# A two-stage convolution kernel: blocks of two channels, with four PSUM banks for each channel's z and result

## The chip, the cores and the metric

One core of a Trainium2 chip runs the whole kernel. The time is device microseconds of one execution, from three runs of the kernel; one further execution was profiled. Engines are TensorE (PE; PEld is its weight load), VectorE (DVE), ScalarE (ACT) and SyncE (SP), which issues all transfers.

## The reference, cut to what matters

```python
hx = _implicit_filter(z, Xw1, Xb1, Xw2, Xb2, Xw3, Xb3, Xwo, Xfreq, t, deltas)
hy = _implicit_filter(z, Yw1, Yb1, Yw2, Yb2, Yw3, Yb3, Ywo, Yfreq, t, deltas)
k = jnp.einsum('ijk,imk->ijmk', hx, hy)[0]
k = jnp.transpose(k, (2, 0, 1))
fft_size = 2 * L
k_f = jnp.fft.rfft2(k, s=(fft_size, fft_size)) / fft_size
u_f = jnp.fft.rfft2(x.astype(jnp.float32), s=(fft_size, fft_size))
y = jnp.fft.irfft2(u_f * k_f, s=(fft_size, fft_size))[..., :L, :L]
out = y + x * bias[:, None, None]
```

x is [4 images, 64 channels, 256, 256] in float32. Each channel has its own filter, and that filter is an outer product of a row filter hx and a column filter hy, which small networks make. So the two-dimensional convolution of a channel is two one-dimensional causal ones, and each of these is a product with a triangular Toeplitz matrix of the filter's taps.

## The kernel before, in words

At the start the two networks run (line 242 on TensorE) and the filters go to DRAM reversed (`filters_reversed`). A transfer that reads them back with steps [1, 1] makes a Toeplitz matrix of them in SBUF (`t_stage`, lines 158 to 166).

Then 64 channels run, in 16 rounds of TURN = 4; the last round stands apart from the loop. For each channel TensorE has two stages. **Stage 1** (lines 251 to 285) multiplies along one axis: for each of the four images, a tile of 32 partitions of x and of the taps, four such tiles side by side in the array. That is a group of four matmuls, 38 groups in all: 12 of t_hi with x_hi or x_lo, 6 of t_lo, 20 of t_raw with x_raw in plain float32. Their results, z, fill four banks of PSUM. **Stage 2** (lines 287 to 302) multiplies z by the second Toeplitz matrix with the whole 128x128 array: 18 matmuls of 512 columns in two halves q, into four other banks.

The products are split: a float32 value is hi + lo in a rounded format. ScalarE makes the hi parts (`split_t`, `split_x`, and `evacuate`, which writes z_hi), DVE the lo parts by subtraction (`split_t`, `split_x`, `split_z`). DVE also finishes the result: `finish_y` (line 429) adds bias times x (`x_side`) to the product and writes `y_out`. SP stores y_out and loads x_raw, x_side and t_stage one round ahead; all transfers stand in one queue in the order in which SP issues them.

Every engine's order is written out by hand, with semaphores between them. In PSUM, `psz` holds z of every channel (only channel 0's lies in psy) and `psy` holds every result. TensorE alternates, stage 1 of channel c + 1, then stage 2 of channel c:

```python
for c in range(TURN):
    if not last or c + 1 < TURN:
        stage1(i, c + 1)
    else:
        pe.wait_ge(z_lo_done, 2 * PAIRS // TURN * (TURN * i + c + 1))
    stage2(i, c)
```

Stage 1 waits until the z before it has been split by DVE (line 270), stage 2 until y_out of the channel before it has been made from the same half of psy (line 299). The buffers x_raw, t_stage, t_hi, t_lo and t_raw are four deep, x_hi, x_lo, z_hi and z_lo two, y_out and x_side eight halves.

## Time and profile before

| what | value |
|---|---|
| median of three runs | 597.22 us (596.68 to 597.37) |
| the profiled execution | 597.41 us, its span 595.2 us |
| PE busy | 582.3 us, 98% of the span, 10950 matmul instructions |
| PEld busy | 504.8 us, 85% |
| DVE busy | 432.0 us, 73% |
| ACT busy | 241.9 us, 41% |
| moved | 219.11 MB, mean 368 GB/s over the span |
| TensorE's granted clock | 0.994 of full speed on the mean |

The span runs from the first to the last instruction; the execution's time has 2.2 us more around it. A matmul's end is modelled, since matmuls are pipelined, so that a busy PE says little of its pace. What counts is the distance between the starts of successive matmuls, which the order of time shows.

### The profile page before, as it was taken

What the parts mean: (1) busy time and instruction counts of PE and PEld (TensorE: products, weight loads), DVE (VectorE), ACT (ScalarE), POOL (GpSimd) and SP (SyncE); (2) the same over time, 40 slices, a digit from 0 to 9 for tenths busy, and PEclk for the clock granted to TensorE, in tenths of its full rate; (3) what the DMA queues carried; (4) which work ended last, traced back from release to release, by engine and by line L of the source; (5) the groups of instructions that cost most, each with busy time, mean ns of one, the idle gap of its engine ahead of it and who ended that gap; (6) DMA issues with size and microseconds to landing.
All of it is one profiled execution on the core that took longest, in us unless ns stands there. A gap on an engine that the chain in (4) does not pass through costs nothing.

```text
span 595.2 us, 26236 instructions
## 1 busy us (share of the span) xinstructions
PE 582.3 (98%) x10950; PEld 504.8 (85%) x10951; DVE 432.0 (73%) x670; ACT 241.9 (41%) x456; POOL 0.2 (0%) x4
## 2 busy tenths in 40 slices
PE   8699999999999999999999999999999999999997
PEld 3598888888898888888888888889888888888885
DVE  6268678778778777777877877877877777787775
ACT  3243434434443443533443443444344354344331
POOL 0000000000000000000000000000000000000000
PEclk9899999999999999999999999999999999999999
DMA  5699999999999999999999999999999999999964
GB/s 190 224 364 382 393 373 391 390 383 385 380 391 384 397 375 392 395 379 373 396 388 387 388 385 389 386 389 382 386 389 391 390 394 387 376 396 391 373 244 177
DMA packets 68639, 219.11 MB, mean 368 GB/s; under 512 B 10513, under 2 KB 27665, under 8 KB 60433
## 3 DMA queue, kind: packets, MB, share of 16 engines
q1 hardware_dynamic: 68624, 218.90, 97.1%
q8 instruction: 11, 0.18, 0.1%
q14 instruction: 4, 0.02, 0.0%
HBM read 151.56 MB, written 67.31 MB: 368 GB/s over the span
## 4 chain that ended last, share of the span: by engine, by line
PE 94%; DVE 2%; DMA 1%; SPq 1%; issue 1%; ACT 0%; DVEq 0%
PE psz L255 48%; PE psy L293 17%; PE psy L294 15%; PE psy L295 15%; DMA t_stage<-filters_reversed 1%; DVE z_lo L417 1%; SPq L162 1%; PE psy L228 1%; DVE y_out L429 0%; DMA filters_reversed<-grow 0%; DVE turns L383 0%; DVE rest L389 0%; DVE whole L386 0%; ACT z_hi L341 0%; PE psz L242 0%
## 5 line engine op out<-in xcount | busy, mean ns | idle before, releaser
L417 DVE TENSOR_TENSOR z_lo<-psz,z_hi 128x512 fp32r<-128x512 f32 x252 | 156.5, 684 | 137.5 <-ACT z_hi L341 137.5
L341 ACT CAST z_hi<-psz 128x512 fp32r<-128x512 f32 x252 | 129.5, 601 | 183.3 <-PE psz L255 183.3
L429 DVE SCALAR_TENSOR_TENSOR y_out<-x_side,bias_bc,psy 128x512 f32<-128x512 f32 x256 | 173.9, 741 | 1.0 <-PE psy L295 1.0
L293 PE MATMUL psy<-z_hi,t_hi 128*128 128x512 f32 x384 | 156.2, 407 | 0.8 <-issue 0.5
L255 PE MATMUL psz<-t_raw,x_raw 32*128 32x32 f32 (+4 forms) x5040 | 154.5, 273 | 0.9 <-issue 0.9
L255 PEld LDWEIGHTS psz<-t_raw,x_raw 32*128 32x128 f32 x5040 | 153.1, 188 | 1.0 <-issue 1.0
L295 PE MATMUL psy<-z_lo,t_hi 128*128 128x512 f32 x384 | 150.6, 392 | 0.0
L294 PE MATMUL psy<-z_hi,t_lo 128*128 128x512 f32 x384 | 150.5, 392 | 0.0
L255 PE MATMUL psz<-t_hi,x_hi 32*128 32x256 f32 x1512 | 94.6, 286 | 3.2 <-DVE z_lo L417 3.2
L335 ACT CAST x_hi<-x_raw 128x768 fp32r<-128x768 f32 x64 | 53.4, 835 | 102.6 <-DMA x_raw<-x_dram 102.6
L255 PEld LDWEIGHTS psz<-t_hi,x_hi 32*128 32x128 f32 x1512 | 73.0, 185 | 25.2 <-issue 21.9
L255 PE MATMUL psz<-t_hi,x_lo 32*128 32x256 f32 x1512 | 87.6, 271 | 0.0
L293 PEld LDWEIGHTS psy<-z_hi,t_hi 128*128 128x128 f32 x384 | 72.0, 188 | 17.7 <-issue 1.6
L295 PEld LDWEIGHTS psy<-z_lo,t_hi 128*128 128x128 f32 x384 | 72.0, 188 | 15.2
L294 PEld LDWEIGHTS psy<-z_hi,t_lo 128*128 128x128 f32 x384 | 72.1, 188 | 13.8
L255 PEld LDWEIGHTS psz<-t_hi,x_lo 32*128 32x128 f32 x1512 | 73.1, 186 | 0.0
L410 DVE TENSOR_TENSOR x_lo<-x_raw,x_hi 128x768 fp32r<-128x768 f32 x64 | 61.0, 953 | 3.4 <-ACT x_hi L335 3.0
L329 ACT CAST t_hi<-t_stage 128x512 fp32r<-128x512 f32 x63 | 39.3, 623 | 40.4 <-DMA t_stage<-filters_reversed 39.3
L255 PE MATMUL psz<-t_lo,x_hi 32*128 32x256 f32 x1512 | 53.7, 274 | 0.0
L255 PEld LDWEIGHTS psz<-t_lo,x_hi 32*128 32x128 f32 x1512 | 48.5, 188 | 0.0
L404 DVE TENSOR_TENSOR t_lo<-t_stage,t_hi 128x512 fp32r<-128x512 f32 x63 | 43.1, 685 | 5.8 <-ACT t_hi L329 5.8
L330 ACT COPY t_raw<-t_stage 128x160 f32<-128x160 f32 x63 | 20.3, 322 | 0.0
(34 smaller groups left out, 55.0 us busy)
## 6 DMA issues: line engine op xcount, KB each, us to landing
x_raw<-x_dram SPq DMA_DIRECT2D x64, 1024.0 KB, 12.3
x_side<-x_turned_dram SPq DMA_DIRECT2D x128, 512.0 KB, 11.8
out_dram<-y_out SPq DMA_DIRECT2D x128, 512.0 KB, 11.0
t_stage<-filters_reversed SPq DMA_DIRECT2D x256, 32.0 KB, 6.9
t_stage<-filters_reversed SPq DMA_DIRECT2D x64, 128.0 KB, 10.2
nets<-networks SPq DMA_DIRECT2D x2, 194.0 KB, 2.5
decay_sb<-decay SPq DMA_DIRECT2D x1, 128.0 KB, 3.2
filters_reversed<-grow SPq DMA_DIRECT2D x4, 32.0 KB, 1.9
```

The source lines that it names most:

```text
L255: mm = pe.matmul(bank[:, g // 2, g % 2, jc, 0:n], x_part[rows, u, jc * P:jc * P + P], t_part[rows, at + TILE * u:S + at], start=start, sto ...
L293: pe.matmul(ps, hi, z_hi[:, s, q, h, :, :], start=start, stop=False)
L294: pe.matmul(ps, lo, z_hi[:, s, q, h, :, :], start=False, stop=False)
L295: return pe.matmul(ps, hi, z_lo[:, s, q, h, :, :], start=False, stop=stop)
L329: nc.scalar.copy(t_hi[:, k, :, :], t_stage[:, k, :, :]).then_inc(t_hi_done, 1)
L330: nc.scalar.copy(t_raw[:, k, :], t_stage[:, k, 0, SPLIT * TILE:S]).then_inc(t_raw_done, 1)
L335: nc.scalar.copy(x_hi[:, c % 2, :, :], x_raw[:, k, 0:SPLIT, :]).then_inc(x_hi_done, 1)
L341: nc.scalar.copy(z_hi[:, c % 2, q, :, a, :], bank[:, q, a, :, :]).then_inc(z_hi_done, 1)
L404: nc.vector.tensor_tensor(t_lo[:, k, :, :], t_stage[:, k, :, :], t_hi[:, k, :, :].bitcast(F32), ALU.subtract).then_inc(t_split, 1)
L410: nc.vector.tensor_tensor(x_lo[:, s, :, :], x_raw[:, k, 0:SPLIT, :], x_hi[:, s, :, :].bitcast(F32), ALU.subtract).then_inc(x_split, 1)
L417: nc.vector.tensor_tensor(z_lo[:, c % 2, q, :, a, :], bank[:, q, a, :, :], z_hi[:, c % 2, q, :, a, :].bitcast(F32), ALU.subtract).then_inc ...
L429: nc.vector.scalar_tensor_tensor(out=y_out[:, q, h, :, :], in0=x_side[:, q, h, :, :], scalar=scale, in1=psy[:, s, h, :, :], op0=ALU.mult, ...
```

## The change

Channels now go in blocks of two. TensorE runs stage 1 of both channels of a block, then stage 2 of both. Even channels have the four banks of psy, odd ones those of psz: z is written there, and stage 2 writes its result over it, half by half, once DVE has split that half. So stage 1 waits until y_out of the channel two before it is finished (all four pieces), and stage 2 waits for z_lo of its own half. DVE and ScalarE do the same work in another order, and SP issues both channels' loads, x first, ahead of the block's four stores.

```diff
--- before.py
+++ after.py
@@ -132,6 +132,8 @@
         y_product = sem("y_product")
         y_done = sem("y_done")
 
+
+        banks = (psy, psz)
         halves = [slice(0, ORDER), slice(ORDER, P)]
 
         def layer_product(l, f):
@@ -200,17 +202,18 @@
                 load_side(0, q)
 
             def iteration(i, last):
-                for c in range(TURN):
-                    if not last:
-
-                        sp.wait_ge(t_split, TURN * i + c + 1)
-                        sp.wait_ge(z_product, TURN * i + c + 1)
-                        sp.wait_ge(t_raw_done, TURN * i + c + 1)
-                        load_t_x(i + 1, c, t_landed[c])
-                        load_t_y(i + 1, c)
-                        load_x(i + 1, c)
-                    for q in (2 * c, 2 * c + 1):
-                        sp.wait_ge(y_done, 2 * PAIRS * i + 2 * q + 6)
+                for block in range(0, TURN, 2):
+                    for c in (block, block + 1):
+                        if not last:
+
+                            sp.wait_ge(t_split, TURN * i + c + 1)
+                            sp.wait_ge(z_product, TURN * i + c + 1)
+                            sp.wait_ge(t_raw_done, TURN * i + c + 1)
+                            load_x(i + 1, c)
+                            load_t_x(i + 1, c, t_landed[c])
+                            load_t_y(i + 1, c)
+                    for q in range(2 * block, 2 * block + 4):
+                        sp.wait_ge(y_done, 2 * PAIRS * i + 2 * q + 10)
                         store_y(i, q)
                         if not last:
                             load_side(i + 1, q)
@@ -258,7 +261,7 @@
 
             def stage1(i, c, first=False):
                 k, s = c % TURN, c % 2
-                bank = psy if first else psz
+                bank = banks[s]
                 hi, lo, raw = x_hi[:, s], x_lo[:, s], x_raw[:, k]
                 pe.wait_ge(x_split, TURN * i + c + 1)
                 if first:
@@ -267,7 +270,7 @@
                     pe.wait_ge(t_split, TURN * i + c + 1)
                     pe.wait_ge(t_raw_done, TURN * i + c + 1)
 
-                    pe.wait_ge(z_lo_done, 2 * PAIRS // TURN * (TURN * i + c))
+                    pe.wait_ge(y_done, 4 * (TURN * i + c) + 4)
                 for jc in range(2):
                     for u in range(SPLIT):
                         for_images(bank, jc, u, hi, t_hi[:, k, 0, :], 0, jc == 0 and u == 0, False)
@@ -287,6 +290,7 @@
             def stage2(i, c):
                 k, s = c % TURN, c % 2
                 far, near = slice(0, H), slice(H, S)
+                bank = banks[s]
 
                 def terms(ps, q, taps, h, start, stop):
                     hi, lo = t_hi[:, k, 1, taps], t_lo[:, k, 1, taps]
@@ -296,20 +300,20 @@
 
                 for q in range(2):
 
-                    pe.wait_ge(y_done, 4 * (TURN * i + c) + 2 * q + 2)
-                    terms(psy[:, q, 0, :, :], q, near, 0, True, True).then_inc(y_product, 1)
-                    terms(psy[:, q, 1, :, :], q, far, 0, True, False)
-                    terms(psy[:, q, 1, :, :], q, near, 1, False, True).then_inc(y_product, 1)
+                    pe.wait_ge(z_lo_done, 4 * (TURN * i + c) + 2 * q + 2)
+                    terms(bank[:, q, 0, :, :], q, near, 0, True, True).then_inc(y_product, 1)
+                    terms(bank[:, q, 1, :, :], q, far, 0, True, False)
+                    terms(bank[:, q, 1, :, :], q, near, 1, False, True).then_inc(y_product, 1)
 
             stage1(0, 0, first=True)
 
             def iteration(i, last):
-                for c in range(TURN):
-                    if not last or c + 1 < TURN:
-                        stage1(i, c + 1)
-                    else:
-                        pe.wait_ge(z_lo_done, 2 * PAIRS // TURN * (TURN * i + c + 1))
+                for c in range(0, TURN, 2):
+                    stage1(i, c + 1)
                     stage2(i, c)
+                    stage2(i, c + 1)
+                    if not last or c + 2 < TURN:
+                        stage1(i, c + 2)
 
             with pe.Fori(0, ITERS - 1) as i:
                 iteration(i, False)
@@ -334,7 +338,8 @@
                 act.wait_ge(x_landed[k], 16 * (i + c // TURN + 1))
                 nc.scalar.copy(x_hi[:, c % 2, :, :], x_raw[:, k, 0:SPLIT, :]).then_inc(x_hi_done, 1)
 
-            def evacuate(i, c, bank):
+            def evacuate(i, c):
+                bank = banks[c % 2]
                 act.wait_ge(z_product, TURN * i + c + 1)
                 for q in range(2):
                     for a in range(2):
@@ -348,15 +353,13 @@
             act.wait_ge(t_landed[0], 16)
             nc.scalar.copy(t_hi[:, 0, 1, :], t_stage[:, 0, 1, :]).then_inc(t_hi_done, 1)
             split_t(0, 1)
-            evacuate(0, 0, psy)
 
             def iteration(i, last):
                 for c in range(TURN):
+                    evacuate(i, c)
                     if not last or c + 2 < TURN:
                         split_t(i, c + 2)
                         split_x(i, c + 2)
-                    if not last or c + 1 < TURN:
-                        evacuate(i, c + 1, psz)
 
             with act.Fori(0, ITERS - 1) as i:
                 iteration(i, False)
@@ -368,7 +371,7 @@
             for q in range(PAIRS):
                 dve.sem_inc(y_stored[q], 16)
 
-            dve.sem_inc(y_done, 4)
+            dve.sem_inc(y_done, 8)
             for f in range(2):
                 dve.wait_ge(nets_landed[f], 16)
                 nc.vector.tensor_scalar(rate[:, f:f + 1], cols[f][:, LAYERS:LAYERS + 1], 1.0 / TWO_PI, None,
@@ -410,7 +413,8 @@
                 nc.vector.tensor_tensor(x_lo[:, s, :, :], x_raw[:, k, 0:SPLIT, :],
                                         x_hi[:, s, :, :].bitcast(F32), ALU.subtract).then_inc(x_split, 1)
 
-            def split_z(i, c, bank):
+            def split_z(i, c):
+                bank = banks[c % 2]
                 for q in range(2):
                     for a in range(2):
                         dve.wait_ge(z_hi_done, 4 * (TURN * i + c) + 2 * q + a + 1)
@@ -427,7 +431,7 @@
                     for h in range(2):
                         dve.wait_ge(y_product, 2 * PAIRS * i + 2 * q + h + 1)
                         nc.vector.scalar_tensor_tensor(out=y_out[:, q, h, :, :], in0=x_side[:, q, h, :, :],
-                                                       scalar=scale, in1=psy[:, s, h, :, :],
+                                                       scalar=scale, in1=banks[c % 2][:, s, h, :, :],
                                                        op0=ALU.mult, op1=ALU.add).then_inc(y_done, 1)
 
             split_x(0, 0)
@@ -439,16 +443,20 @@
             nc.vector.tensor_tensor(t_lo[:, 0, 1, :], t_stage[:, 0, 1, :], t_hi[:, 0, 1, :].bitcast(F32),
                                     ALU.subtract).then_inc(t_split, 1)
             split_t(0, 1)
-            split_z(0, 0, psy)
 
             def iteration(i, last):
-                for c in range(TURN):
-                    if not last or c + 2 < TURN:
+                for c in range(0, TURN, 2):
+                    more = not last or c + 2 < TURN
+                    split_z(i, c)
+                    if more:
                         split_t(i, c + 2)
                         split_x(i, c + 2)
-                    if not last or c + 1 < TURN:
-                        split_z(i, c + 1, psz)
+                    split_z(i, c + 1)
                     finish_y(i, c)
+                    finish_y(i, c + 1)
+                    if more:
+                        split_t(i, c + 3)
+                        split_x(i, c + 3)
 
             with dve.Fori(0, ITERS - 1) as i:
                 iteration(i, False)
```

Three places in the orders. Names are those above; ISA and REGISTER_ALU rows set registers or carry waits.

TensorE before, where stage 2 of one channel ends and stage 1 of the one after the next begins:

```order
L293 MATMUL psy<-z_hi,t_hi 128x512
L294 MATMUL psy<-z_hi,t_lo 128x512
L295 MATMUL psy<-z_lo,t_hi 128x512
L263 REGISTER_ALU
L270 REGISTER_ALU [waits t_raw_done,t_split,x_split]
L255 MATMUL psz<-t_hi,x_hi 128x256 [waits z_lo_done]
L255 MATMUL psz<-t_hi,x_hi 128x256 x3
L255 MATMUL psz<-t_hi,x_lo 128x256 x4
```

TensorE now, between the two stages 2 of a block:

```order
L297 MATMUL psy<-z_hi,t_hi 128x512
L298 MATMUL psy<-z_hi,t_lo 128x512
L299 MATMUL psy<-z_lo,t_hi 128x512
L303 REGISTER_ALU
L297 MATMUL psz<-z_hi,t_hi 128x512 [waits z_lo_done]
L298 MATMUL psz<-z_hi,t_lo 128x512
L299 MATMUL psz<-z_lo,t_hi 128x512
```

and between its two stages 1:

```order
L258 MATMUL psy<-t_raw,x_raw 128x64 x4
L258 MATMUL psy<-t_raw,x_raw 128x32 x4
L266 REGISTER_ALU
L273 ISA [waits t_raw_done,t_split,x_split]
L258 MATMUL psz<-t_hi,x_hi 128x256 [waits y_done]
L258 MATMUL psz<-t_hi,x_hi 128x256 x3
L258 MATMUL psz<-t_hi,x_lo 128x256 x4
```

Stage 2 is now followed by another stage 2, into the other four banks, and stage 1 by another stage 1; at both places a wait remains.

DVE now, behind the even channel's y_out (psy), up to the next lo parts:

```order
L432 REGISTER_ALU [waits side_landed2,y_stored2]
L433 REGISTER_ALU [waits y_product]
L433 SCALAR_TENSOR_TENSOR y_out<-x_side,bias_bc,psz 128x512
L432 REGISTER_ALU
L433 SCALAR_TENSOR_TENSOR y_out<-x_side,bias_bc,psz 128x512 [waits y_product]
L432 REGISTER_ALU [waits side_landed3,y_stored3]
L433 SCALAR_TENSOR_TENSOR y_out<-x_side,bias_bc,psz 128x512 [waits y_product]
L432 REGISTER_ALU
L433 SCALAR_TENSOR_TENSOR y_out<-x_side,bias_bc,psz 128x512 [waits y_product]
L406 REGISTER_ALU
L407 TENSOR_TENSOR t_lo<-t_stage,t_hi 128x512 [waits t_hi_done]
L413 TENSOR_TENSOR x_lo<-x_raw,x_hi 128x768 [waits x_hi_done]
```

Before, one t_lo and x_lo stood behind each channel's y_out, followed by the next z_lo; now both channels' y_out stand together.

SP before, the loads of a channel and its first store:

```order
L162 ISA [waits t_raw_done,z_product,t_split]
L162 DMA t_stage<-filters_reversed 32x256 x4
L166 ISA
L166 DMA t_stage<-filters_reversed 128x256
L146 ISA
L146 DMA x_raw<-x_dram 128x2048
L213 ISA
L156 ISA [waits y_done]
L156 DMA out_dram<-y_out 128x1024
L151 DMA x_side<-x_turned_dram 128x1024
```

SP now, the loads of a block's two channels:

```order
L148 ISA [waits t_raw_done,z_product,t_split]
L148 DMA x_raw<-x_dram 128x2048
L164 ISA
L164 DMA t_stage<-filters_reversed 32x256 x4
L168 ISA
L168 DMA t_stage<-filters_reversed 128x256
L209 REGISTER_ALU
L148 ISA [waits t_raw_done,z_product,t_split]
L148 DMA x_raw<-x_dram 128x2048
L164 ISA
L164 DMA t_stage<-filters_reversed 32x256 x4
L168 ISA
```

Before, a channel's loads stood between the stores of two channels, with x last; now x is first, and the second channel's loads come before any store of the block.

## Rows read from the trace of the kernel before

**Rows 1.** GB/s that the DMA engines moved, the page's 40 slices of the span.

```profile
GB/s 190 224 364 382 393 373 391 390 383 385 380 391 384 397 375 392 395 379 373 396 388 387 388 385 389 386 389 382 386 389 391 390 394 387 376 396 391 373 244 177
```

**Rows 2.** The chain of waits in order of time: start us, us, what.

```profile
66.70 4.50 PE psz L255 x128
569.06 4.50 PE psz L255 x127
```

**Rows 3.** DVE in order of time, one channel: start us, us, what, idle before.

```profile
309.86 2.48 DVE L417 TENSOR_TENSOR z_lo<-psz,z_hi 128x512 fp32r<-128x512 f32 x4 [2.17 <-ACT z_hi L341]
312.26 2.71 DVE L429 SCALAR_TENSOR_TENSOR y_out<-x_side,bias_bc,psy 128x512 f32<-128x512 f32 x4
314.89 0.69 DVE L404 TENSOR_TENSOR t_lo<-t_stage,t_hi 128x512 fp32r<-128x512 f32 x1
315.49 0.95 DVE L410 TENSOR_TENSOR x_lo<-x_raw,x_hi 128x768 fp32r<-128x768 f32 x1
```

**Rows 4.** ScalarE's wait (total, times, longest us); x_raw's DMA issues, last number landing.

```profile
ACT x_hi L335 <- DMA x_raw<-x_dram: 102.6, 61, 2.1
...
x_raw<-x_dram SPq DMA_DIRECT2D x64, 1024.0 KB, 12.3
```

**Rows 5.** TensorE in order of time, the middle of a stage 2.

```profile
302.23 0.39 PE L295 MATMUL psy<-z_lo,t_hi 128*128 128x512 f32 x1
302.46 0.39 PE L293 MATMUL psy<-z_hi,t_hi 128*128 128x512 f32 x1
```

**Rows 6.** TensorE in order of time, from stage 1 to stage 2.

```profile
300.07 0.28 PE L255 MATMUL psz<-t_raw,x_raw 32*128 32x32 f32 x4
300.27 0.50 PE L293 MATMUL psy<-z_hi,t_hi 128*128 128x512 f32 x1
300.61 0.40 PE L294 MATMUL psy<-z_hi,t_lo 128*128 128x512 f32 x1
```

**Rows 7.** TensorE in order of time, the t_lo and t_raw groups of a stage 1.

```profile
306.04 0.84 PE L255 MATMUL psz<-t_lo,x_hi 32*128 32x256 f32 x24
306.72 2.43 PE L255 MATMUL psz<-t_raw,x_raw 32*128 32x160 f32 x80
309.08 0.50 PE L293 MATMUL psy<-z_hi,t_hi 128*128 128x512 f32 x1
```

**Rows 8.** TensorE in order of time, from stage 2 to stage 1.

```profile
304.27 0.39 PE L295 MATMUL psy<-z_lo,t_hi 128*128 128x512 f32 x1
304.59 0.39 PE L255 MATMUL psz<-t_hi,x_hi 32*128 32x256 f32 x4
304.81 0.28 PE L255 MATMUL psz<-t_hi,x_lo 32*128 32x256 f32 x4
```

**Rows 9.** TensorE's sequencer, line 314: min/median/max ns, first and last start us.

```profile
L314 PEldq COMPARE_BRANCH  x15: 76/208/251, 62.4 to 556.0; - x15
```

**Rows 10.** TensorE in order of time, at the start and at the end.

```profile
27.82 0.40 PE L255 MATMUL psz<-t_hi,x_hi 32*128 32x256 f32 x4 [3.22 <-DVE z_lo L417]
...
51.57 0.50 PE L293 MATMUL psy<-z_hi,t_hi 128*128 128x512 f32 x1
...
587.01 0.47 PE L293 MATMUL psy<-z_hi,t_hi 128*128 128x512 f32 x1 [0.33 <-DVE y_out L429]
```

**Rows 11.** DVE in order of time, at the start.

```profile
24.47 0.69 DVE L404 TENSOR_TENSOR t_lo<-t_stage,t_hi 128x512 fp32r<-128x512 f32 x1 [1.50 <-ACT t_hi L329]
```

**Rows 12.** ScalarE in order of time, at the start.

```profile
31.39 0.62 ACT L329 CAST t_hi<-t_stage 128x512 fp32r<-128x512 f32 x1 [4.68 <-DMA t_stage<-filters_reversed]
...
32.14 0.83 ACT L335 CAST x_hi<-x_raw 128x768 fp32r<-128x768 f32 x1
```

**Rows 13.** ScalarE in order of time, mid-run, and channel 63's x_hi.

```profile
309.24 2.06 ACT L341 CAST z_hi<-psz 128x512 fp32r<-128x512 f32 x4 [2.54 <-PE psz L255]
...
569.37 0.84 ACT L335 CAST x_hi<-x_raw 128x768 fp32r<-128x768 f32 x1 [1.61 <-DMA x_raw<-x_dram]
```

**Rows 14.** One window: busy us by engine, TensorE's clock, DMA share, GB/s.

```profile
66.60:560.20 493.60, 493.60 (x9525) 434.26 (x9524) 370.39 (x561) 209.00 (x392) 0.00 (x0) 1.00 1.02 386
```


## The prediction

> **What bounds the kernel now.** I read the page's busy times first, then the chain of waits, then the order of time on each engine. TensorE is busy for 98% of the span (the table above), and in the chain its stage 1 begins at 66.70 us and, 57 channels later, at 569.06 us [rows 2]: (569.06 - 66.70) / 57 = 8.813 us a channel, with no idle time inside. TensorE alone sets the pace there. DVE works 6.8 us of the 8.8: four z_lo in 2.48, four y_out in 2.71, t_lo 0.69 and x_lo 0.95 [rows 3]; ScalarE less, though it waits 61 times, 102.6 us together, for x to land [rows 4]. No wait of theirs reaches TensorE after the start.
>
> What is to be gained is inside TensorE's stream. In stage 2, matmuls follow each other at 0.23 us, also where the second half begins, which has a wait of its own (302.23 to 302.46) [rows 5]. From the last group of stage 1 to the first matmul of stage 2 it is 0.20 us (300.07 to 300.27), and from there to the second 0.34 (to 300.61) [rows 6]. Twenty groups of t_raw take from 306.72 to 309.08, where stage 2 starts, and the last ones some 0.10 each [rows 7]. So a change from stage 1 to stage 2 costs (0.20 - 0.10) + (0.34 - 0.23) = 0.21 us. Back again: 304.27 to 304.59 is 0.32 where 0.23 is normal, and 304.59 to 304.81 is 0.22 where groups follow at 0.11 [rows 8, 7]: 0.20 us. One round is 0.41 us of each 8.81. I call one such change a turn.
>
> What a turn is made of decides the forecast. Two things differ at it: the tile form (four 32x128 tiles against one 128x128), and that a new stage with its waits begins. The Trainium skill, TensorEngine Tiling (Array Packing), section Key Properties, says that changing the tiling mode drains the engine, while another tile of the same mode does not. By it the new borders between equal stages cost nothing; had the stage's beginning been the cause, they would cost a turn each and the sum below would lose its main term. The trace has half of the answer: the wait in the middle of stage 2 costs nothing [rows 5], so for stage 2 a wait is not the cause. For stage 1 no row shows two in a row; a change of data type inside it, from t_lo to t_raw, costs nothing (the six t_lo groups up to it take 306.72 - 306.04 = 0.68, or 0.11 each) [rows 7].
>
> **The change part by part.** The sum is made against the profiled execution: 597.4 us, its span 595.2 and 2.2 around it; the median of the runs shown is 597.22, 0.2 less.
>
> Turns. From channel 4 on there are 60 stages 1. Before, each has a turn on both sides, 120. Now they stand in 30 pairs, with 60 turns. Saved: 60 x 0.205 = 12.3 us. The new stage-1-to-stage-1 borders (31) I price at 0, after the nearest rows, [rows 5, 7]; the upper bound is a whole turn each, 31 x 0.2 = 6.2 us, the lower is 0, since matmuls at their normal spacing can't be undercut. Every second of these borders, 15, also holds the loop's branch, 208 ns on the sequencer [rows 9], then register work and waits. It used to lie under stage 2; now only queued stage-1 matmuls cover it. Between 0 and 15 x 0.2 = 3 us; I take 0, and keep 3 for the range.
>
> The first channels. Now stage 1 of channel 1 waits for all z_lo of channel 0: TensorE is idle 3.22 us until 27.82, so it stopped at 24.60 [rows 10]. With a bank set per channel this wait is gone. Next is t_lo of channel 1, which ends at 24.47 + 0.69 = 25.2 [rows 11]. So stage 1 of channel 1 runs 25.2 to 29.7 and stage 2 of channel 0 to 34.0. Then something is late: ScalarE has t and x of channel 2 ahead of z_hi of channel 1, and t lands at 31.39, so x_hi ends at 32.97 [rows 12]; x_lo (0.95) ends at 33.9, and two z_lo (1.2) at 35.2. Stage 2 of channel 1 starts there, and with 4.2, 4.5 and 4.5 us for it and stages 1 of channels 2 and 3 these are done at 48.4. Before, the same work ended at 51.57 [rows 10]: 3.2 us saved. y_out of channel 0 ends at 36.4 + 2.7 = 39.1, just ahead of stage 1 of channel 2 at 39.4.
>
> The end. Stage 2 of channel 63 waits 0.33 us for y_out to free its bank [rows 10]; with a bank set of its own it does not. From its start the last products, y_out and store follow as before. Saved: 0.3 us.
>
> The new waits in steady state cost nothing if this holds. A block takes 2 x 8.81 - 0.41 = 17.2 us; put 0 where stage 1 of the odd channel starts; stage 2 of the even one starts at 4.4, of the odd one at 8.6, the next stage 1 at 12.8. ScalarE starts z_hi 0.2 and DVE z_lo 0.8 us after a stage 1 ends (309.08; 309.24; 309.86) [rows 3, 13]. Even z_lo: 0.8 to 3.2, wanted at 4.4. t_lo and x_lo: to 4.8. Odd z_lo: 5.2 to 7.6, wanted at 8.6. Even y_out: 7.6 to 10.2, wanted by the next stage 1 at 12.8. Odd y_out: to 13.8, since its last product comes at 12.8, wanted at 17.2. Then t_lo and x_lo to 15.4, wanted at 17.2. The least margin is 1.0 us; DVE's work per block is unchanged.
>
> Loads. SP now sends x before t and both channels' loads before the block's four stores. It used to reach a channel's loads only after the store of the channel before. x of a channel now leaves at the block's start or 4.4 us into it, and ScalarE wants it one block and some 3 us later: 20 us, where x takes 12.3 to land [rows 4]. ScalarE's wait of 1.7 us for x should vanish; as it hides beside TensorE, it brings nothing. The stores wait behind 4 us more of loads; y_out has eight buffers, one round of four channels, so that costs nothing either.
>
> Sum: 597.4 - 12.3 - 3.2 - 0.3 = **581.6 us**.
>
> **The rivals.** A change under 0.2% (1.2 us) is about what a measurement of this kernel can't tell from none.
>
> A: the DMA engines become the bound. From 66.6 to 560.2 us they are fully busy (1.02) at 386 GB/s [rows 14], and x takes 12.3 us to land though 1 MB alone would need far less: the queue is never empty. The forecast asks for 386 x 8.81 / 8.61 = 395 GB/s. If 386 is all there is, the queue grows, which 8 us of margin takes up for long, and the last x decides. It landed at 569.37 [rows 13]; ahead of it there are now a store of 1 MB and side loads of 1 MB less, 5.4 us, so 564.0; x_hi and x_lo 1.8, two stages 8.6, and from the start of the last stage 2 to the end 595.2 - 587.0 = 8.2 [rows 10]: 582.6 of span, 584.8 us. For it: the full queue. Against: slices with 395 to 397 GB/s [rows 1].
>
> B: a turn belongs to the beginning of stage 1, not to the tile form. Then 31 borders cost 0.2 us: 587.8; with the loop's branch on top, 591.
>
> C: the change doesn't do what it says, since the turns come back as waits of the same size, z_lo or y_out being later than I drew: 597 less the start, 594, or no change. Against it stand margins of 1 us or more.
>
> D, slower: the transfers, bunched (two x and t, then four stores and four side loads in one go), run at a lower rate than now. The place is x_raw's landing ahead of x_hi; the price is 545 us times the loss of rate. From 584.8 it reaches 597.4 at 386 x 545 / (545 + 12.6) = 377 GB/s. The lowest slice in the middle has 373 [rows 1]; if that became the mean, it would be 584.8 + 19 = 604 us. Against: single slices are low, their neighbours high, and the bytes are the same. The Trainium skill, DMA: Bandwidth & Descriptors, section Specifications, has about 358 GB/s from HBM for a core. By it the 219 MB would need 612 us; the trace's 386 exceeds it, so here the measurement decides.
>
> **How the numbers follow.** The forecast within 3 us: 0.57. A: 0.13. B: 0.13. C: 0.07, of which 0.04 within 0.2% of now. D: 0.08. Other small mishaps that keep half of the gain: 0.02. So faster by over 0.2% is 0.88, within it 0.05, slower 0.07 (D less what of it ends near now). The range: 578.5 below (a start that gains 6 rather than 3 us), 591 above, which takes in A, B and the branch.
>
> **What would show it.** In the profile after: stage 1 of every second channel 17.2 us apart; 0.10 us from the last t_raw group of one stage 1 to the next; at a turn still 0.32 and 0.22; stage 1 of channel 1 at about 25.2, stage 2 of channel 2 at about 48.4; ScalarE's wait for x gone; 395 GB/s or so. Wrong would be: TensorE idle until z_lo or y_out in each block (C), 0.2 us extra at equal stages' borders (B), x landing later and later until x_hi waits again (A), or that with a rate under 386 (D).

## The result, and the profile after

| | before | after |
|---|---|---|
| median of the runs side by side | 596.95 us (595.24 to 597.37, 4 runs) | 589.0 us (588.08 to 591.59, 4 runs) |
| ratio, 95% interval | | 0.9879 (0.9842 to 0.9916) |
| the profiled execution, its span | 597.4, 595.2 us | 589.1, 587.1 us |
| stage 2 of channel 2 starts | 51.57 us | 54.77 us |
| from there to the end of the span | 543.7 us | 532.3 us |

The change gained 8 us where 15.6 were forecast. The last two lines say where the rest is: the steady part gained 11.4 us, the start lost 3.2. They come from one profiled execution each, and the start of one execution is not exact: e_thin below, whose loads differ only from the second round on, had 57.36, and e_bthin, its counterpart of the kernel before, 53.38. That pair shows the loss too, 4.0 us. The ratios here and below compare fast executions with fast ones; two slow ones of e_body's ten are left out of its numbers.

**The steady part.** TensorE in order of time, at the four kinds of border (start us, us, what). They answer to [rows 5 to 8].

```profile
308.08 2.43 PE L258 MATMUL psy<-t_raw,x_raw 32*128 32x160 f32 x80
310.47 0.39 PE L258 MATMUL psz<-t_hi,x_hi 32*128 32x256 f32 x4
310.69 0.29 PE L258 MATMUL psz<-t_hi,x_lo 32*128 32x256 f32 x4
...
314.97 0.50 PE L297 MATMUL psy<-z_hi,t_hi 128*128 128x512 f32 x1
315.31 0.40 PE L298 MATMUL psy<-z_hi,t_lo 128*128 128x512 f32 x1
...
318.95 0.39 PE L299 MATMUL psy<-z_lo,t_hi 128*128 128x512 f32 x1
319.18 0.39 PE L297 MATMUL psz<-z_hi,t_hi 128*128 128x512 f32 x1
...
323.03 0.39 PE L299 MATMUL psz<-z_lo,t_hi 128*128 128x512 f32 x1
323.35 0.39 PE L258 MATMUL psy<-t_hi,x_hi 32*128 32x256 f32 x4
323.57 0.28 PE L258 MATMUL psy<-t_hi,x_lo 32*128 32x256 f32 x4
...
324.12 0.31 PE L258 MATMUL psy<-t_hi,x_hi 32*128 32x256 f32 x4
324.26 0.28 PE L258 MATMUL psy<-t_hi,x_lo 32*128 32x256 f32 x4
...
325.49 2.43 PE L258 MATMUL psy<-t_raw,x_raw 32*128 32x160 f32 x80
327.75 0.36 PE L258 MATMUL psz<-t_hi,x_hi 32*128 32x256 f32 x4
327.96 0.28 PE L258 MATMUL psz<-t_hi,x_lo 32*128 32x256 f32 x4
...
332.23 0.50 PE L297 MATMUL psy<-z_hi,t_hi 128*128 128x512 f32 x1
```

Between two stages 2 it is 0.23 us (318.95 to 319.18), the normal spacing: this border is free. Between two stages 1, the twenty t_raw groups take 2.26 us up to the next stage (325.49 to 327.75), and 2.39 us (308.08 to 310.47) in every second block, where the loop's branch lies. Before, they took 2.36 and a tenth of that was the turn, so up to the next stage this border is free, and the branch costs 0.13 to 0.15. Behind the border it is not quite free: the first group of the new stage 1 takes 0.21 (327.75 to 327.96), where the same form in the middle of a stage takes 0.14 (324.12 to 324.26). These 0.07 us come at the beginning of every stage 1, also behind a turn (323.35 to 323.57). The turns that are left cost what they did: 0.34 behind the first matmul of stage 2 (314.97 to 315.31), 0.32 and 0.22 going back (323.03, 323.35, 323.57). Stage 2 of the even channel starts 314.97 to 332.23 = 17.26 us apart, and 17.41 us over a branch: 17.33 on the mean, where 17.2 was forecast. Two channels before took 17.62, so a block without a branch saves 0.36 us, not 0.41.

Most of a turn thus belongs to the tile form, as forecast; 0.07 of it belongs to the beginning of stage 1. The Trainium skill, TensorEngine Tiling (Array Packing), section Key Properties, lets only a change of the tiling mode drain the engine; the 0.23 between two stages 2 and the 2.26 up to the next stage 1 agree with it. What the 0.07 are made of, no run shows.

The waits: engine and line, for what; total us, times, longest. No wait of TensorE for z_lo or y_out is among them. Even z_lo starts 0.74 us after its stage 1 (311.21 against 310.47), as drawn.

```profile
ACT z_hi L346 <- PE psy L258: 290.1, 32, 9.4
...
DVE y_out L433 <- PE psz L299: 19.9, 33, 0.6
...
PE psz L258 <- issue: 4.1, 2, 2.7
```

ScalarE's wait for x, 102.6 us before [rows 4], has come down to 0.5 (last number of the group's row), though x takes 14.5 us to land and not 12.3 (the row of its DMA issues):

```profile
L339 ACT CAST x_hi<-x_raw 128x768 fp32r<-128x768 f32 x64 | 55.1, 861 | 0.5 <-DMA x_raw<-x_dram 0.5
...
x_raw<-x_dram SPq DMA_DIRECT2D x64, 1024.0 KB, 14.5
```

**The start.** TensorE in order of time again.

```profile
24.88 0.39 PE L258 MATMUL psz<-t_hi,x_hi 32*128 32x256 f32 x4 [0.53 <-DVE t_lo L407]
...
27.01 1.85 PE L258 MATMUL psz<-t_raw,x_raw 32*128 32x160 f32 x54
31.57 1.53 PE L258 MATMUL psz<-t_raw,x_raw 32*128 32x128 f32 x26 [2.71 <-issue]
33.03 0.80 PE L297 MATMUL psy<-z_hi,t_hi 128*128 128x512 f32 x1
...
34.48 0.63 PE L297 MATMUL psy<-z_hi,t_hi 128*128 128x512 f32 x1
34.91 0.63 PE L298 MATMUL psy<-z_hi,t_lo 128*128 128x512 f32 x1
...
39.95 0.40 PE L297 MATMUL psz<-z_hi,t_hi 128*128 128x512 f32 x1
...
49.65 0.27 PE L258 MATMUL psz<-t_hi,x_lo 32*128 32x224 f32 x1
51.31 0.38 PE L258 MATMUL psz<-t_hi,x_lo 32*128 32x224 f32 x3 [1.40 <-issue]
...
54.77 0.50 PE L297 MATMUL psy<-z_hi,t_hi 128*128 128x512 f32 x1
```

Stage 1 of channel 1 starts at 24.88, as forecast (25.2). Then TensorE stops inside it for 2.71 us, with "issue" as the releaser: no operand was late. Windows show its clock after that: the columns are busy us with instruction counts of PE, PEld, DVE, ACT and POOL, then the clock, the DMA share and GB/s.

```profile
25.00:29.00 4.00, 3.86 (x126) 3.67 (x126) 2.48 (x4) 1.47 (x3) 0.00 (x0) 1.00 0.92 324
32.10:38.70 6.60, 6.60 (x31) 5.33 (x28) 5.19 (x9) 3.00 (x6) 0.00 (x0) 0.50 1.03 356
39.50:43.50 4.00, 4.00 (x19) 3.32 (x18) 2.79 (x4) 0.27 (x1) 0.00 (x0) 1.00 1.04 392
66.60:560.20 493.60, 493.52 (x9724) 443.28 (x9721) 377.78 (x570) 203.38 (x405) 0.00 (x0) 1.00 1.03 393
```

From 32 to 39 us the granted clock is 0.50, the 1.2 GHz level, and stage 2 of channel 0 goes at 0.43 us a matmul (34.48 to 34.91), not 0.23. A second stop, 1.40 us, comes at 49.65.

What stops TensorE shows in the DMA view. Beside the queue of the data stands a second one; for the window 29.2 to 30.3 us its row is

```profile
q8 instruction: 1, 0.02, 5.3%
```

and between 30.3 and 32 us, or between 70 and 550 us, this queue has none. Such a transfer brings 16,384 bytes of instructions. This one landed at 30.2, and TensorE resumed at 31.57. The Trainium skill, Runtime: NRT & Kernel Launch, section Instruction fetch mechanics, has instructions fetched in blocks of 16 KiB, which are 256 instructions, the next while the present one runs, and the crossing mostly hidden. In the loop that agrees, and more: from 70 to 550 us this queue fetches no block at all. In the first pass it does not: 2.7 us in the open.

### The profile page after: what moved, and what is told of

It reads as the page before. It is cut to its first block, busy times and chain, and to the rows that moved or that the text cites. A ratio compares the mean times of both kernels' runs of the same rounds, so it can differ in the third digit from the quotient of the medians.

```text
span 587.1 us, 26191 instructions
## 1 busy us (share of the span) xinstructions
PE 574.5 (98%) x10951; PEld 507.3 (86%) x10951; DVE 433.9 (74%) x670; ACT 229.3 (39%) x456; POOL 0.2 (0%) x4
## 4 chain that ended last, share of the span: by engine, by line
PE 95%; DVE 1%; DMA 1%; issue 1%; SPq 1%; ACT 0%; DVEq 0%
PE psz L258 24%; PE psy L258 24%; PE psy L297 9%; PE psy L298 8%; PE psy L299 8%; PE psz L298 7%; PE psz L297 7%; PE psz L299 7%; DMA t_stage<-filters_reversed 1%; SPq L164 1%; PE psy L231 0%; DVE turns L386 0%; DMA filters_reversed<-grow 0%; DVE rest L392 0%; DVE whole L389 0%
## 5 line engine op out<-in xcount | busy, mean ns | idle before, releaser
L421 DVE TENSOR_TENSOR z_lo<-psy,z_hi 128x512 fp32r<-128x512 f32 x128 | 79.4, 682 | 91.6 <-ACT z_hi L346 91.6
L433 DVE SCALAR_TENSOR_TENSOR y_out<-x_side,bias_bc,psz 128x512 f32<-128x512 f32 x128 | 90.8, 744 | 20.0 <-PE psz L299 19.9
L421 DVE TENSOR_TENSOR z_lo<-psz,z_hi 128x512 fp32r<-128x512 f32 x128 | 79.4, 683 | 18.7 <-ACT z_hi L346 18.7
L433 DVE SCALAR_TENSOR_TENSOR y_out<-x_side,bias_bc,psy 128x512 f32<-128x512 f32 x128 | 87.0, 738 | 1.8 <-PE psy L299 1.8
L258 PE MATMUL psz<-t_raw,x_raw 32*128 32x160 f32 (+4 forms) x2560 | 79.0, 273 | 2.7 <-issue 2.7
L258 PEld LDWEIGHTS psz<-t_raw,x_raw 32*128 32x128 f32 x2560 | 78.1, 187 | 2.9 <-issue 2.9
L297 PE MATMUL psy<-z_hi,t_hi 128*128 128x512 f32 x192 | 79.7, 415 | 0.0
L346 ACT CAST z_hi<-psz 128x512 fp32r<-128x512 f32 x128 | 65.8, 601 | 32.5 <-PE psz L258 32.5
L258 PE MATMUL psy<-t_raw,x_raw 32*128 32x160 f32 (+4 forms) x2560 | 77.9, 272 | 0.0
L258 PEld LDWEIGHTS psy<-t_raw,x_raw 32*128 32x128 f32 x2560 | 77.1, 187 | 0.0
L299 PE MATMUL psy<-z_lo,t_hi 128*128 128x512 f32 x192 | 75.7, 394 | 0.0
## 6 DMA issues: line engine op xcount, KB each, us to landing
x_raw<-x_dram SPq DMA_DIRECT2D x64, 1024.0 KB, 14.5
```

The source lines that it names most:

```text
L258: mm = pe.matmul(bank[:, g // 2, g % 2, jc, 0:n], x_part[rows, u, jc * P:jc * P + P], t_part[rows, at + TILE * u:S + at], start=start, sto ...
L297: pe.matmul(ps, hi, z_hi[:, s, q, h, :, :], start=start, stop=False)
L299: return pe.matmul(ps, hi, z_lo[:, s, q, h, :, :], start=False, stop=stop)
L346: nc.scalar.copy(z_hi[:, c % 2, q, :, a, :], bank[:, q, a, :, :]).then_inc(z_hi_done, 1)
L421: nc.vector.tensor_tensor(z_lo[:, c % 2, q, :, a, :], bank[:, q, a, :, :], z_hi[:, c % 2, q, :, a, :].bitcast(F32), ALU.subtract).then_inc ...
L433: nc.vector.scalar_tensor_tensor(out=y_out[:, q, h, :, :], in0=x_side[:, q, h, :, :], scalar=scale, in1=banks[c % 2][:, s, h, :, :], op0=A ...
```

## The experiments

Each was run beside the kernel before (medians 596.94, 596.35 and 597.28 us in the three sets). Ratios are to it; the changed kernel has 0.9879.

**e_double**, two turns more a block: the first two groups of the next even stage 1 are put between the halves of the odd stage 2.

```diff
-                    stage2(i, c + 1)
-                    if not last or c + 2 < TURN:
-                        stage1(i, c + 2)
+                    stage2(i, c + 1, c + 2 if more else None)
+                    if more:
+                        stage1(i, c + 2, part="rest")
```

> The first eight matmuls of stage 1 of the next even channel are put between the halves of stage 2 of the odd channel: two more changes of tile form in each of 31 blocks, no work added. If the tile form is what a turn costs: 0.41 us a block, 12.7 us more than the changed kernel (about 602). If a turn is the start of a stage with its waits: no more than 2 us more, since the number of stages is the same. A stall on y_out at the earlier place could add up to 0.3 us a block; the trace tells it.

Measured: 603.44 us (602.0 to 606.9), ratio 1.0096 (1.0061 to 1.0131); 14.4 us over the changed kernel, or 0.23 us for each of 62 turns. The turn's price is confirmed by adding it: TensorE in order of time, in the middle of the odd stage 2:

```profile
331.95 0.39 PE L303 MATMUL psz<-z_lo,t_hi 128*128 128x512 f32 x1
332.27 0.39 PE L258 MATMUL psy<-t_hi,x_hi 32*128 32x256 f32 x4
332.49 0.29 PE L258 MATMUL psy<-t_hi,x_lo 32*128 32x256 f32 x4
332.71 0.50 PE L301 MATMUL psz<-z_hi,t_hi 128*128 128x512 f32 x1
333.04 0.40 PE L302 MATMUL psz<-z_hi,t_lo 128*128 128x512 f32 x1
```

Again 0.32 and 0.22 one way, 0.22 and 0.33 the other.

**e_pause**: TensorE waits for channel 0's four z_lo before stage 1 of channel 1, as before the change.

```diff
             stage1(0, 0, first=True)
+            pe.wait_ge(z_lo_done, 4)
```

> One line is added: TensorE waits for all z_lo of channel 0 before stage 1 of channel 1, as before the change; the rest is the changed kernel. Theory F (instruction fetch: in the first pass through its code TensorE runs out of instructions, whose 16384-byte blocks come by DMA, and work resumes 1.36 us after a block has landed): the pause of some 3 us only takes the place of the 2.7 us stop inside stage 1 of channel 1, which shrinks under 1 us; stage 2 of channel 2 starts within 1.5 us of 54.8 us, the time is 587 to 591 us. Rival R (the start was lost to the new order of loads or to waits on data): the pause comes on top, stage 2 of channel 2 starts at 57 us or later, the time is 592 us.

Measured: 589.43 us (588.45 to 592.15), ratio 0.9864 (0.9832 to 0.9896). By the median the pause costs nothing that can be measured, as theory F has it. The profiled execution speaks less plainly. It took 592.15 us, the slowest of the four, and had stage 2 of channel 2 at 57.67, both of which rival R named:

```profile
29.14 0.58 PE L258 MATMUL psz<-t_hi,x_hi 32*128 32x256 f32 x4 [4.76 <-DVE z_lo L422]
...
35.84 1.07 PE L258 MATMUL psz<-t_raw,x_raw 32*128 32x128 f32 x26 [0.82 <-issue]
```

The first stop shrinks, to 0.82 us from 2.71. But the pause was 4.76 us long, the granted clock was 0.50 behind it (27 to 33 us), and the block's transfer began only between 33.0 and 33.5. Since e_thin, without a pause, began the same stage 2 at 57.36, this one start can't tell F from R. What stands is that the other three executions, with the pause, took 588.45 to 589.91.

**e_loop**: the loop begins with stage 1 of both channels, so that its branch lies behind a stage 2; 16 more warm-up matmuls stand ahead.

```diff
-            stage1(0, 0, first=True)
             def iteration(i, last):
                 for c in range(0, TURN, 2):
+                    stage1(i, c)
                     stage1(i, c + 1)
                     stage2(i, c)
                     stage2(i, c + 1)
-                    if not last or c + 2 < TURN:
-                        stage1(i, c + 2)
```

> TensorE's loop begins with stage 1 of channel 0, so the loop's branch stands behind a stage 2, and the 304 instructions of the first stage 1 are no longer outside the loop; stage 1 of channel 0 waits for both halves of t, 4.5 us later than now. If the branch costs what the trace of the changed kernel shows (0.12 to 0.15 us a round): the border in question goes to 0.10 us and 2 us are saved in steady state, 17.26 us a block everywhere. Theory F: one block of instructions fewer in the first pass, so the stops in it are 1 to 3 us less together, and the time is 584 to 588 us. Rival R: the later start costs its 4.5 us, 591 us.

Measured: 596.21 us (591.38 to 598.48, 10 runs), ratio 0.9985 (0.9959 to 1.0011). Both expectations missed, 584 to 588 and 591. It is slower than the changed kernel by 7 us, though its blocks are 17.26 to 17.30 us apart but for one of 18.84 near the end, so the branch's 0.15 us is gone. In the profiled execution, a quicker one of 594.0 us, stage 2 of channel 2 came at 59.22, 4.45 us late; what the others lost besides is not shown. TensorE in order of time has three stops.

```profile
23.62 0.39 PE L258 MATMUL psy<-t_hi,x_hi 32*128 32x256 f32 x4 [2.48 <-issue]
...
29.43 1.28 PE L258 MATMUL psy<-t_raw,x_raw 32*128 32x96 f32 x18 [1.63 <-issue]
...
52.97 0.36 PE L258 MATMUL psz<-t_hi,x_lo 32*128 32x192 f32 x3 [1.57 <-issue]
```

It also tells whose stops they are. The warm-up adds 16 matmuls and 16 weight loads, 32 instructions, or four groups. The stop in stage 1 of channel 3, which was in the tenth group (the second x_lo 32x224), is now in the sixth (x_lo 32x192): four groups earlier in the program, at the same count. Windows from 0 to just inside the stop, first the changed kernel, then this one, give the counts (first two brackets):

```profile
0.00:50.00 50.00, 42.71 (x600) 30.50 (x601) 25.53 (x55) 15.05 (x31) 0.20 (x4) 0.90 0.80 277
```

```profile
0.00:52.00 52.00, 45.24 (x599) 31.05 (x600) 25.15 (x56) 14.78 (x31) 0.20 (x4) 0.93 0.77 267
```

1201 and 1199. The first stop of the changed kernel is at 698 by the same view (window 0 to 30), 503 earlier; two blocks of 256 would be 512, and these columns leave out waits and register work. e_loop's stop at 29.43 falls at 442 (window 0 to 28.4), 256 before that. The stop belongs to the count of instructions, not to a wait of the program.

**e_body**: the loop is rotated, so that its branch lies between the two stages 2.

```diff
+            stage1(0, 1)
+            stage2(0, 0)
             def iteration(i, last):
                 for c in range(0, TURN, 2):
-                    stage1(i, c + 1)
-                    stage2(i, c)
                     stage2(i, c + 1)
                     if not last or c + 2 < TURN:
                         stage1(i, c + 2)
+                        stage1(i, c + 3)
+                        stage2(i, c + 2)
```

> TensorE's loop is rotated so that its branch stands between the two stages 2 of a block, where matmuls are 0.23 us apart; the staged start stays. The border with 0.23 instead of 0.11 us goes, 15 x 0.15 = 2.2 us: every block 17.26 us. Against it stand 340 more instructions ahead of the loop, that is one or two more instruction blocks in the first pass: 0 to 3 us. So 587 to 590 us.

Measured: 588.9 us (585.13 to 590.25, 8 runs), ratio 0.9872 (0.9849 to 0.9894). Blocks in the loop are 17.26 to 17.31, so 15 x 0.14 = 2 us are saved there; but the straight code ahead of it is longer, a third stop comes in the first pass (1.85 us, ended at 69.28) and one near the end, and the total is the same.

**e_swap**: SP's order of before (t before x, loads between the stores), all else changed.

```diff
-                for block in range(0, TURN, 2):
-                    for c in (block, block + 1):
+                for c in range(TURN):
...
-                            load_x(i + 1, c)
                             load_t_x(i + 1, c, t_landed[c])
                             load_t_y(i + 1, c)
-                    for q in range(2 * block, 2 * block + 4):
+                            load_x(i + 1, c)
+                    for q in (2 * c, 2 * c + 1):
```

> SP's order of before the change (t before x, the loads of the odd channel after the stores of the even one), all else as changed. My forecast said that SP's new order only removes ScalarE's wait for x, which hides beside TensorE: the same time as the changed kernel within 1.5 us (588 to 590.5). If it is needed: x or t of odd channels land late, z_hi behind them in ScalarE's queue and stage 2 after it wait, 592 us or more.

Measured: 590.0 us (588.8 to 591.84), ratio 0.9913 (0.9884 to 0.9943); blocks 17.26 and 17.41. SP's new order brings 1 us or nothing.

**e_early**: at the start x of channel 2 goes right behind the first t, ahead of t of channel 1.

```diff
             load_t_x(0, 0, t_first_landed)
-            load_t_x(0, 1, t_landed[1])
+            load_x(0, 2)
             sp.wait_ge(rows_stored[1], 32)
             load_t_y(0, 0)
+            load_t_x(0, 1, t_landed[1])
```

> At the start x of channel 2 is issued right after the first four taps' loads instead of after all of them, and t of channel 0 before that of channel 1: 1 MB moves while the DMA engines are idle. Theory F (instruction blocks late in the first pass, transfers ahead of them): less is queued at 25 to 29 us, the first stop shrinks by 1 to 2 us, the time falls to 586 to 588. If the first pass is bound by the request of the block: no change, 589.

Measured: 591.59 us (590.52 to 591.85), ratio 0.9931 (0.9913 to 0.9949): a miss. t of channel 1 was late for it, and stage 1 of channel 1 started at 27.66 instead of 24.88.

**e_quiet**: x of channel 3 and the sides 2 to 7 are held back at the start, so that t and the instruction blocks meet a short queue.

```diff
+            load_x(0, 2)
+            load_side(0, 0)
+            load_side(0, 1)
             for c in range(2, TURN):
-                load_x(0, c)
-                load_side(0, 2 * c - 4)
-                load_side(0, 2 * c - 3)
                 load_t_x(0, c, t_landed[c])
                 load_t_y(0, c)
-            for q in range(PAIRS - 4, PAIRS):
+            sp.wait_ge(z_product, 2)
+            load_x(0, 3)
+            for q in range(2, PAIRS):
                 load_side(0, q)
```

> At the start SP holds x of channel 3 and the side loads 2 to 7 back until stage 1 of channel 1 is done, so that few data transfers are under way from 26 to 29 us. If the instruction block comes late because it stands behind data (F1): its transfer starts well ahead of 29.3 us, the 2.7 us stop in stage 1 of channel 1 falls under 1 us, the clock stays at 2.4 GHz, stage 2 of channel 2 starts at 50 to 52 us, the time is 584 to 586 us. If the block is asked for so late whatever the traffic (F2): its transfer still starts at 28 to 29 us, the stop stays over 2 us, the time stays at 589. Rival R (data waits): stops with a data releaser.

Measured: 590.92 us (589.3 to 593.13), ratio 0.9885 (0.9852 to 0.9918). The start came nearly as F1 expected: the block's transfer began between 27.5 and 28.0 us, not at 29.2 or later, so with a short queue it comes earlier; the first stop was 1.07 us, with no half clock behind it, and stage 2 of channel 2 at 50.69, 4.1 us earlier than in the changed kernel. But from there to the end it took 540.5 us, not 532.3. The blocks are uneven, 17.3 to 18.7 us, and the waits name new ones:

```profile
ACT t_hi L335 <- DMA t_stage<-filters_reversed: 89.4, 33, 4.5
...
PEld psz L299 <- DVE z_lo L423: 10.6, 25, 1.4
```

The DMA engines were fully busy all the while (share 1.03, 390 GB/s). What was not moved in the first 30 us was missing later.

**e_light** and **e_light2**, the same kernel twice: stage 2 has only its z_hi times t_hi matmuls, 6 of 18, so TensorE has 24 x 0.23 = 5.5 us less to do in a block and the result lacks the small terms.

```diff
-                    pe.matmul(ps, hi, z_hi[:, s, q, h, :, :], start=start, stop=False)
-                    pe.matmul(ps, lo, z_hi[:, s, q, h, :, :], start=False, stop=False)
-                    return pe.matmul(ps, hi, z_lo[:, s, q, h, :, :], start=False, stop=stop)
+                    return pe.matmul(ps, hi, z_hi[:, s, q, h, :, :], start=start, stop=stop)
```

> The changed kernel with stage 2 cut to its z_hi x t_hi product (the two correction products are left out): TensorE needs about 5.9 us a channel instead of 8.67, all transfers stay. It measures what the DMA engines can do on this mix. If 393 GB/s (the changed kernel's rate) is near their ceiling: 8.3 to 8.7 us a channel, 390 to 410 GB/s, 560 to 590 us, TensorE waiting on data. If there is room: under 550 us.

> The run with stage 2 cut to z_hi times t_hi (6 of 18 matmuls of 512 columns) once more, now timed in rounds, since its 585.85 us stood on one execution. Theory (all 219 MB need 585 us or so, whatever TensorE does): 584 to 587 us. Rival (that execution was a bad one): below 581.6 us, the forecast.

Measured: 585.85 us (one execution); then 584.63 us (582.72 to 588.11, 4 runs), ratio 0.9792 (0.975 to 0.9833). TensorE is busy only 81% of the window below and now waits for z_lo 57 times and for y_out 31 times, yet the time falls by 4 to 5 us only (584.6 against 589.0; by the ratios 0.9%). The window answers to the last one of the changed kernel above:

```profile
66.60:560.20 493.60, 399.29 (x9017) 350.35 (x9017) 380.54 (x575) 205.47 (x406) 0.00 (x0) 0.90 1.03 394
```

394 GB/s against 393, both at a DMA share of 1.03. With a third of stage 2 left, the bytes still come no faster. That late data stand behind TensorE's waits is likely, though not followed wait by wait: ScalarE waits for t 28 times, 48.7 us together, where it was 3 times and 8.7 us in the changed kernel.

```profile
ACT t_hi L331 <- DMA t_stage<-filters_reversed: 48.7, 28, 4.4
```

**e_thin**, **e_bthin**, **e_qthin**: the changed kernel, the one before and e_quiet, each with half of every x_side load left out from the second round on, 31 MB of 219; that half of the results has an old x.

```diff
-                            load_side(i + 1, q)
+                            load_side(i + 1, q, part=512)
```

> The changed kernel, but from the second round on each x_side load brings only half of its 512 KB (the other half of x_side stays as it was, so half of the results have bias times an old x). About 31 MB of 219 fall away. Theory (TensorE's stream sets the time of the changed kernel, the DMA engines only just keep up): no change, 588 to 590 us, stage 2 at the same alternating 17.26 and 17.41 us, the stops for instruction blocks in the first 70 us still there. Rival (the DMA engines set the end already): 580 to 586 us.

> The kernel before with the same halved x_side loads. Theory: TensorE sets its pace too, so no change, 596 to 597.5 us, 8.81 us a channel; the change is then worth the same 8 us with the DMA engines relieved as with all the bytes. Rival: part of the 597 is DMA, then 590 to 595.

> The quiet start (x of channel 3 and the sides 2 to 7 held back until two z products are done) together with the halved x_side loads. The quiet start alone took stage 2 of channel 2 from 54.8 to 50.7 us, and ended at 590.9, with irregular blocks behind it. Theory (the DMA engines, full at 390 GB/s, took the 4 us back): with them relieved the blocks are regular at 17.33 and the 4 us stay: 584 to 586 us. Rival (something else ate them, such as the later order of loads): 588 to 591 us, and blocks stay irregular.

Measured:

| kernel | median, range us | ratio, 95% interval | stage 2 of ch. 2 | from there to the end |
|---|---|---|---|---|
| e_thin | 591.53 (587.57 to 592.24) | 0.9885 (0.9854 to 0.9916) | 57.36 | 532.3 |
| e_bthin | 597.24 (594.91 to 601.33) | 1.0006 (0.998 to 1.0032) | 53.38 | 543.9 |
| e_qthin | 588.41 (587.55 to 590.42) | 0.9851 (0.9825 to 0.9878) | 53.27 | 532.4 |
| e_quiet | 590.92 | 0.9885 | 50.69 | 540.5 |
| e_pause | 589.43 | 0.9864 | 57.67 | 532.3 |
| changed kernel | 589.0 | 0.9879 | 54.77 | 532.3 |

The window of e_thin:

```profile
66.60:560.20 493.60, 493.60 (x9805) 443.74 (x9802) 377.25 (x569) 200.80 (x399) 0.00 (x0) 1.00 0.96 332
```

With 332 GB/s instead of 393 the rest takes the same 532.3 us: the changed kernel is bound by TensorE, not by the DMA engines, and so was the one before (543.9 against 543.7). Relieved of those bytes, the quiet start keeps regular blocks (532.4 instead of 540.5), so it was the DMA engines that took its gain. Its 588.4 missed the expected 584 to 586; the profiled execution, 587.6 us, had its start at 53.27, not 50.69. e_thin's median, 591.5, lies above the expected 588 to 590 as well, and its start came 2.6 us later than the changed kernel's. In this table the executions of the changed kind have blocks of 17.26 and some 17.4, all but e_quiet's; what differs between them is the start.

## Why the prediction was half wrong

**What bounded the kernel: right.** TensorE's stream, before and after (e_thin, e_bthin).

**Turns: right in kind, somewhat mis-sized.** 60 turns fewer were to give 12.3 us, 0.41 a block. A block without a branch saved 0.36, so the term gave 10.9, 1.4 less. The new borders between stages 1, priced at 0, hold the 0.07 us with which every stage 1 begins. e_double confirms that a turn costs some 0.2. Of rival B (a turn belongs to the beginning of stage 1) that small part came true, not its 0.2 us; rival C (turns come back as waits) fell, since no wait of TensorE is left in a block.

**The loop's branch: mis-sized.** Priced at 0 with 15 x 0.2 = 3 us as its bound, it costs some 2.1 us, 15 times 0.14. A row of 208 ns on the sequencer [rows 9] stood in the trace; under stage 2, whose matmuls are long, it had been covered, and under stage 1, with groups at 0.11 us, it is not. e_loop and e_body, which move it under stage 2, remove it.

**The first channels: wrong, and this is the step that failed.** Forecast: 3.2 us saved, stage 2 of channel 2 at 48.4. Measured: 54.77, 3.2 us lost. From 24.88 on, against the working: stage 1 of channel 1 took 8.15 us instead of 4.5 (+3.65, most of it the stop of 2.71, the rest a slow tail), stage 2 of channel 0 6.9 instead of 4.3 (+2.6, the half clock), stage 1 of channel 3 6.24 instead of 4.5 (+1.7, the second stop); less 1.2, since the late z_lo of channel 1 was ready by then, less 0.3 for the earlier start and 0.1 elsewhere: 6.4 in all. The working followed each operand and no instruction. In the first pass instructions come by DMA, and two stages 1 in a row are the densest code of the kernel, 304 matmul and load instructions in 4.5 us against 36 in stage 2's 4.2. Before, the 3.2 us pause for z_lo stood just ahead of that point, and the block had time to arrive: its transfer began between 29.0 and 29.5 us, as in the changed kernel, and TensorE came to the same place later. Before's own stops came at 54 and 60 us and cost 0.8 and 1.1 us. With the pause gone TensorE ran into the block's arrival instead, and by its median e_pause, which puts a pause back, costs nothing.

The working had a second thing wrong in the same term. It took stage 1 of channel 1 at 4.5 us, though before it took 6.13 (27.82 to 33.95): the granted clock was at half behind the 3.22 us pause, as this window of the kernel before shows.

```profile
29.50:32.50 3.00, 3.00 (x60) 3.00 (x60) 0.46 (x1) 1.11 (x3) 0.00 (x0) 0.50 0.93 383
```

So the 3.2 us to be saved were made of 2.6 of idle time and 1.6 of slow clock, less 1.2 for the late z_lo, with 0.2 of a turn. The prediction did not name the clock, and the stop of 2.71 us brought the half clock back, for longer. That the stop is one of instruction delivery is shown by e_loop's shift of four groups and by e_quiet's earlier block. That the half clock follows from a stop is only seen, and its length does not decide it alone: it came behind the stop of 2.7 us, for half as long behind e_qthin's of 1.24, behind e_pause's second of 1.58, and not behind e_quiet's of 1.07, e_early's of 1.87 or e_body's of 1.90. No run changed it alone.

**Loads and SP's order: right** (e_swap). **The end: right** in that the wait of 0.33 us is gone.

**The sum.** 6.4 at the start, and behind it 532.3 us instead of 579.4 - 48.4 = 531.0: 1.3 more, which is 1.4 for the turns (30 blocks, not quite 0.05 each) and 2.1 for the branch, its first passage at 67 us with 0.25 among them, less 1.9 for before's two stops, both behind 51.57, that don't return, and less 0.3 at the end. Less 0.2, since 2.0 us lie around the span and not 2.2. 7.5 us in all, and 581.6 + 7.5 = 589.1.

**Rival A, the DMA engines, given 0.13: too little.** It did not decide here, as e_thin shows, but it stands close behind. All five executions with TensorE's work cut took 582.7 to 588.1 us, above the forecast, and e_quiet lost to the DMA engines what it won at the start. Its 584.8 is near what e_light2 gave. Those runs had late starts too (55.5 and 56.3), so their 584.6 is not the engines' limit alone; whether 581.6 could be reached with all the bytes and a good start stays open. **Rival D** fell: the bunched transfers run at 393 GB/s, not under 386.

## What to carry to other kernels

Price a reordering inside the loop by spacings read at the borders, each against the same form in mid-stage; that carried here to a tenth of a microsecond a block, though 0.05 a block made 1.4 us in all. In the first pass through long straight code count the instructions as well: where a wait is removed ahead of the densest stretch, ask when its next block of instructions arrives, since the freed time may only be waited out elsewhere. And before a gain is added up, ask whether the engine next in line, here the DMA queue at a share of 1.03, could follow; cutting the bound's work without touching the other's is a cheap way to see it.

## What the runs showed of the hardware

A stop of 2.7 us cost more than its length: the granted clock went to 0.50 for some 6.8 us behind it, 2.6 us more. A wait for data did the same in the kernel before: 3.22 us of it, and 0.50 from 29.5 to 32.5 us. TensorE's second stop fell at the same count in the changed kernel and in e_loop (1201 and 1199 in the windows' columns), though that is four groups earlier in e_loop's stage. TensorE's loop of some 1360 matmuls and weight loads fetched no block on queue q8 between 70 and 550 us. And the DMA engines moved 393 to 394 GB/s for 490 us on one core, with TensorE at full work or not; 332 when asked for less, still at a share of 0.96, so that this share says little of what is left.
